# Attention layer with a pipelined FFN: each pair's second product moves behind the next pair's first product, and the split of the hidden values becomes a step of its own

**Trace summary.** How to read it: one execution, slowest core, us unless ns; L and a number is a source line. 1 busy time by engine, 2 the same in 40 slices (tenths; PEclk the granted TensorE clock), 3 DMA queues, 4 the chain that set the end, 5 groups by cost and what they waited for, 6 DMA issues and landing times.

```text
span 1801.9 us, 36811 instructions
## 1 busy us (share of the span) xinstructions
PE 1543.0 (86%) x13056; PEld 1266.0 (70%) x13056; DVE 1131.1 (63%) x3828; ACT 1033.3 (57%) x2674; POOL 152.1 (8%) x107
## 2 busy tenths in 40 slices
PE   4474889998988999898988999898989999787776
PEld 3353677886877787787877777687878787666664
DVE  6676966757665776667666675757676675642221
ACT  1485766666665675566655666666666675652111
POOL 7232200001010000001000000101000000000000
PEclk9687889999999999999999999999999999999988
DMA  5543345655555565556554566546555564566654
GB/s 196 200 172 141 146 141 187 200 176 200 179 197 166 179 208 188 178 174 203 186 194 160 187 201 200 186 150 205 189 197 188 186 202 174 184 214 220 223 198 153
DMA packets 81244, 334.55 MB, mean 186 GB/s; under 512 B 10256, under 2 KB 10256, under 8 KB 64272
## 3 DMA queue, kind: packets, MB, share of 16 engines
q1 hardware_dynamic: 81040, 331.92, 54.6%
HBM read 306.72 MB, written 25.17 MB: 184 GB/s over the span
## 4 chain that ended last, share of the span: by engine, by line
PE 61%; DVE 16%; ACT 9%; DMA 6%; issue 5%; POOL 1%; SPq 1%; DVEq 0%; ACTq 0%; POOLq 0%
PE bank L200 18%; PE bank L201 16%; PE bank L202 16%; PE bank L374 5%; DVE w_sb L907 4%; DMA out<-rows 4%; DVE w_sb L919 4%; PE bank L388 3%; DVE h_lo L996 3%; ACT h_sb L709 2%; ACT h_hi L715 2%; ACT w_sb L637 1%; ACT w_sb L639 1%; PE bank L408 1%; DMA w_split<-w_ring 1%
## 5 line engine op out<-in xcount | busy, mean ns | idle before, releaser
L996 DVE TENSOR_TENSOR h_lo<-h_sb,h_hi 128x512 fp32r<-128x512 f32 x128 | 103.9, 811 | 363.0 <-ACT h_hi L715 363.0
L200 PE MATMUL bank<-xt_hi,w_ring 128*128 128x256 f32 x1024 | 299.2, 292 | 13.5 <-DVE xt_lo L990 8.1
L201 PE MATMUL bank<-xt_lo,w_ring 128*128 128x256 f32 x1024 | 291.5, 285 | 11.4 <-issue 11.4
L200 PE MATMUL bank<-w_ring,h_hi 128*128 128x512 f32 x512 | 225.1, 440 | 82.7 <-DVE h_lo L996 82.5
L202 PE MATMUL bank<-xt_hi,w_ring 128*128 128x256 f32 x1024 | 291.2, 284 | 0.0
L709 ACT ACTIVATE h_sb<-bank,b_col 128x256 f32<-128x256 f32 x256 | 106.5, 466 | 269.2 <-PE bank L202 269.2
L200 PEld LDWEIGHTS bank<-xt_hi,w_ring 128*128 128x128 f32 x1024 | 196.8, 192 | 26.9 <-issue 18.1
L659 ACT COPY pt_sb<-bank 128x512 f32<-128x512 f32 x192 | 111.2, 579 | 176.4 <-PE bank L388 176.4
L201 PE MATMUL bank<-w_ring,h_hi 128*128 128x512 f32 x512 | 211.5, 413 | 0.0
L202 PE MATMUL bank<-w_ring,h_lo 128*128 128x512 f32 x512 | 210.6, 411 | 0.0
L374 PE MATMUL bank<-qk_sb 32*32 32x256 f32 (+7 forms) x4096 | 177.3, 302 | 34.0 <-DVE m L895 33.6
(11 more groups left out here) (120 smaller groups left out, 3027.2 us busy)
## 6 DMA issues: line engine op xcount, KB each, us to landing
w_ring<-w_split SPq DMA_DIRECT2D x128, 1024.0 KB, 4.9
w_ring<-w_split SPq DMA_DIRECT2D x256, 512.0 KB, 3.8
w_split<-w_ring SPq DMA_DIRECT2D x32, 512.0 KB, 3.8
x_raw<-x_t SPq DMA_DIRECT2D x16, 512.0 KB, 5.9
c_raw<-ctx_t SPq DMA_DIRECT2D x16, 512.0 KB, 6.7
u_sb<-x_rows SPq DMA_DIRECT2D x16, 512.0 KB, 5.3
ring_raw<-w SPq DMA_DIRECT2D x32, 256.0 KB, 3.0
out<-rows SPq DMA_DIRECT2D x16, 512.0 KB, 6.1
```

The source lines that it names most:

```text
L200: nc.tensor.matmul(dst, a_hi, b_hi, start=start, stop=False)
L201: nc.tensor.matmul(dst, a_hi, b_lo, start=False, stop=False)
L996: nc.vector.tensor_tensor(h_lo[:], h_sb[:], h_hi[:].bitcast(F32), ALU.subtract).then_inc(h_lo_ok, 1)
```

**Old kernel.**

- time, median of 3 runs: 1814.94 us (1810.75 to 1817.18)
- the profiled execution: its time, its span: 1804.03 us, 1801.9 us
- PE (TensorE) busy: 1543.0 us, 86% of the span
- DVE busy: 1131.1 us, 63%
- ACT busy: 1033.3 us, 57%
- chain that ended last, by engine: PE 61%, DVE 16%, ACT 9%, DMA 6%, issue 5%
- DVE's idle time ahead of `h_lo` (L996), on ACT's `h_hi` (L715): 363.0 us
- HBM traffic over the span; in 1660 to 1680 us: 184 GB/s; 249 GB/s
- load of a W1 pair (1024 KB) and of a W2 tile (512 KB), issue to landing: 4.9 us, 3.8 us
- TensorE's granted clock: 700 to 1000 us; 1720 to 1740 us: 0.97; 0.83

**Reference program.**

```python
def proj(x, W, b):
    return (x @ W.T + b).reshape(B, S, H, dk).transpose(0, 2, 1, 3)
q, k, v = proj(query, Wk, bk), proj(key, Wk, bk), proj(values, Wv, bv)
scores = einsum('bhqd,bhkd->bhqk', q, k) / sqrt(dk)
allow = tril(ones((S, S), bool))
scores_ = softmax(where(allow, scores, NEG)) * allow
distcum, disttotal = cumsum(scores_, -1), sum(scores_, -1, keepdims=True)
dist_scores = sqrt(clip((disttotal - distcum) * abs(i - j), 0, None))
total_effect = clip(exp(dist_scores * -softplus(gammas)), 1e-5, 1e5)
attn = softmax(where(allow, scores * total_effect, NEG))
concat = einsum('bhqk,bhkd->bhqd', attn, v).transpose(0, 2, 1, 3).reshape(B, S, D)
x = layer_norm(query + concat @ Wo.T + bo, ln1_w, ln1_b)
ff = relu(x @ W1.T + b1) @ W2.T + b2          # the FFN: 512 -> 2048 -> 512
out = layer_norm(x + ff, ln2_w, ln2_b)
```

**Patch.** PE now runs `hidden(p + 1)` ahead of `add_hidden(p)`: within a step the calls of `add_hidden` move one place back among the calls of `hidden`, and the last pair that is begun in a step is added in the next. On ACT the copy to `h_hi` leaves `relu` and becomes `hidden_high`, which is called after other work; it waits, as before, for the second product of the pair before (`y_step`). DVE's `hidden_low` follows at new places. SP's list of weight loads is put into the same order. Buffers, arithmetic and the number of instructions of the engines' work stay as they are.

```diff
@@ -262,6 +258,20 @@
             def w2_tile(f):
                 sp.dma_start(w_ring[:, 4 + f % 2].bitcast(F32).rearrange("p n m -> p (n m)"),
                              w2_split[f]).then_inc(w2_in[f % 2], 16)
+
+            def w1_behind(b, p):
+
+                g = NP * b + p
+                if not (isinstance(g, int) and g + 2 >= NP * B):
+                    sp.wait_ge(h_mm, g + 1)
+                    w1_pair((p + 2) % NP)
+
+            def w2_behind(b, p):
+                g = NP * b + p
+                if not (isinstance(g, int) and g + 1 >= NP * B):
+                    for r in range(2):
+                        sp.wait_ge(y_step, 2 * g + r + 1)
+                        w2_tile((2 * p + 2 + r) % FT)
 
             raw_weight(0, wk_raw, wk)
             x_in(0)
...
@@ -309,17 +319,17 @@
                         w1_pair(1)
                         w2_tile(0)
                         w2_tile(1)
-                    b, ps = pairs(i, c)
-                    if older if c == 3 else ffn:
-                        for p in ps:
-                            g = NP * b + p
-                            if not (isinstance(g, int) and g + 2 >= NP * B):
-                                sp.wait_ge(h_mm, g + 1)
-                                w1_pair((p + 2) % NP)
-                            if not (isinstance(g, int) and g + 1 >= NP * B):
-                                for r in range(2):
-                                    sp.wait_ge(y_step, 2 * g + r + 1)
-                                    w2_tile((2 * p + 2 + r) % FT)
+                    if c == 3:
+                        if ffn:
+                            w2_behind(i - 3, NP - 1)
+                        if older:
+                            w1_behind(i - 2, 0)
+                            w1_behind(i - 2, 1)
+                            w2_behind(i - 2, 0)
+                    elif ffn:
+                        for p in (2 + 2 * c, 3 + 2 * c):
+                            w1_behind(i - 3, p)
+                            w2_behind(i - 3, p - 1)
                     if c == 1 and done:
                         sp.wait_ge(out_ok, RT * (i - 4) + RT)
                         alone(sp)
...
@@ -470,7 +480,7 @@
                 if last:
                     transposes(i - 1, 0, 2)
                 if ffn:
-                    add_hidden(i - 3, 2)
+                    add_hidden(i - 3, 1)
                 if now:
                     scores(i, 0, 1)
                 if ffn:
...
@@ -544,14 +554,18 @@
                     scores(i, 2, 0)
                 if last:
                     transposes(i - 1, 2, 2)
+                if ffn:
+                    add_hidden(i - 3, 5)
+                if last:
                     attend(i - 1, 1 - slot, 2)
                 if now:
                     scores(i, 2, 1)
                 if ffn:
+                    hidden(i - 3, 7)
+                if now:
+                    scores(i, 2, 2)
+                if ffn:
                     add_hidden(i - 3, 6)
-                    hidden(i - 3, 7)
-                if now:
-                    scores(i, 2, 2)
                 if older:
                     turn_rows(i - 2, slot, 0)
 
...
@@ -576,18 +590,16 @@
                     pe.wait_ge(qk_ok, NQ * i + 4)
                     queries_keys(i + 1, 0)
                 if older:
+                    hidden(i - 2, 1)
+                if last:
+                    attend(i - 1, 1 - slot, 3)
+                if older:
                     add_hidden(i - 2, 0)
-                if last:
-                    attend(i - 1, 1 - slot, 3)
-                if older:
-                    hidden(i - 2, 1)
                 if ahead:
                     pe.wait_ge(qk_ok, NQ * i + 5)
                     values(i + 1, 0)
                 if now:
                     scores(i, 3, 2)
-                if older:
-                    add_hidden(i - 2, 1)
 
             pe.wait_ge(wk_lo_ok, 1)
             pe.wait_ge(const_ok, CONSTS)
...
@@ -709,6 +721,9 @@
                     e = nc.scalar.activation(h_sb[:, r], h_bank[:, S * r:S * r + S], ACT.Relu,
                                              bias=b1_col[:, 2 * p + r:2 * p + r + 1])
                 e.then_inc(h_ok, 1)
+
+            def hidden_high(i, p):
+                g = NP * i + p
                 act.wait_ge(h_ok, g + 1)
                 if p > 0 or not first(i):
                     act.wait_ge(y_step, 2 * g)
...
@@ -738,6 +753,9 @@
                 if last:
                     turned(i - 1, 0, 2)
                     second_exp(i - 1, 1, 1)
+                if ffn:
+                    hidden_high(i - 3, 2)
+                if last:
                     effect(i - 1, 3)
                 if ffn:
                     relu(i - 3, 3)
...
@@ -806,23 +832,28 @@
 
                 if last:
                     turned(i - 1, 3, 0)
+                if ffn:
+                    hidden_high(i - 3, 7)
+                if older:
+                    rows_high(i - 2, 1)
                 if now:
                     first_exp(i, 2)
-                if older:
-                    rows_high(i - 2, 1)
-                if last:
+                if last:
+                    turned(i - 1, 3, 1)
                     concat_high(i - 1, 2)
-                    turned(i - 1, 3, 1)
                 if now:
                     second_exp(i, 0, 0)
                 if older:
                     relu(i - 2, 0)
+                    hidden_high(i - 2, 0)
                 if last:
                     turned(i - 1, 3, 2)
                 if ahead:
                     qk_copy(i + 1, 0)
                 if now:
                     second_exp(i, 0, 1)
+                if older:
+                    relu(i - 2, 1)
                 if last:
                     reciprocals(i - 1, 3)
                 if now:
...
@@ -1026,32 +1057,32 @@
                     concat_low(i - 2, 3)
                 if last:
                     totals(i - 1, 0)
+                if ffn:
+                    hidden_low(i - 3, 1)
                 if done:
                     finish_rows(i - 4, slot)
+                if now:
+                    mask_scores(i, 0, 0)
+                if last:
+                    running_sums(i - 1, 3)
+                if now:
+                    mask_scores(i, 0, 1)
+                if last:
+                    decayed_scores(i - 1, 2)
                 if ffn:
                     hidden_low(i - 3, 2)
-                if now:
-                    mask_scores(i, 0, 0)
...
```

More of the change, by code:

```diff
@@ L222, in alone @@
             engine.sem_inc(carried)
-        def pairs(i, c):
-            return (i - 2, (0, 1)) if c == 3 else (i - 3, (2 + 2 * c, 3 + 2 * c))
         block = whole.enter_context(nc.Block())
@@ L490, in step @@
                 if ffn:
-                    add_hidden(i - 3, 3)
+                    add_hidden(i - 3, 2)
                 if last:
@@ L509, in step @@
                 if ffn:
-                    add_hidden(i - 3, 4)
+                    add_hidden(i - 3, 3)
                 if now:
@@ L530, in step @@
                 if ffn:
-                    add_hidden(i - 3, 5)
+                    add_hidden(i - 3, 4)
                 if last:
@@ L550, in step @@
                 if ffn:
-                    add_hidden(i - 3, 6)
                     hidden(i - 3, 7)
@@ L554, in step @@
                     scores(i, 2, 2)
+                if ffn:
+                    add_hidden(i - 3, 6)
                 if older:
@@ L562, in step @@
                     scores(i, 3, 0)
-                if ffn:
-                    add_hidden(i - 3, 7)
                 if older:
@@ L570, in step @@
                     scores(i, 3, 1)
+                if ffn:
+                    add_hidden(i - 3, 7)
                 if older:
@@ L578, in step @@
                 if older:
-                    add_hidden(i - 2, 0)
+                    hidden(i - 2, 1)
                 if last:
@@ L582, in step @@
                 if older:
-                    hidden(i - 2, 1)
+                    add_hidden(i - 2, 0)
                 if ahead:
@@ L755, in step @@
                 if ffn:
+                    hidden_high(i - 3, 3)
                     relu(i - 3, 4)
@@ L764, in step @@
                     second_exp(i - 1, 2, 1)
+                if ffn:
+                    hidden_high(i - 3, 4)
                 if now:
@@ L782, in step @@
                     deviation1(i - 2)
+                if ffn:
+                    hidden_high(i - 3, 5)
                 if now:
@@ L794, in step @@
                     second_exp(i - 1, 3, 1)
+                if ffn:
+                    hidden_high(i - 3, 6)
+                if last:
                     reciprocals(i - 1, 2)
@@ L832, in step @@
                 if older:
-                    relu(i - 2, 1)
+                    hidden_high(i - 2, 1)
                 if ahead:
@@ L1028, in step @@
                     totals(i - 1, 0)
+                if ffn:
+                    hidden_low(i - 3, 1)
```

(30 more changed lines are left out.)

**Estimate beforehand.** The prediction took PE to bound the kernel, losing time to waits for h_lo. It kept about 26 us where all stages run and 25 us in the tail, 51 us in sum, from 1815 to 1764 us, range 1738 to 1792 us.

**After the run.** Run time went down by 6.8%.

The changed kernel takes 1692.26 us (median of 4 runs, 1686.94 to 1692.78) where the kernel before took 1813.97 us beside it: a ratio of 0.9322, 95% interval 0.9297 to 0.9348, 122 us less. The forecast was 1764 us, with 1738 us as the lower end of its range. The direction was right; the gain is more than twice as large as forecast.

The account below looks back on a forecast made before the run.

Parts of the forecast that it names:

- PE bounds the kernel: Whole kernel: PE holds 61% of the chain of waits and is busy in 86% of the span.
- it waits for the low part of the hidden values: PE idles for h_lo: 46.8 us ahead of the second product where all stages run, 35.7 us in the tail.
- The new order puts relu under the second product of the pair before, and both splits under the next first product.: In the tail, relu, high copy and low part, about 1.9 us of PE's idle time per pair, fall under other products.
- The most that the new order can free directly is the 82.5 us of those waits: Whole kernel: h_lo waits of 46.8 and 35.7 us cap the direct gain at 82.5 us; 51 us of it kept.
- Where all stages run, 26 us: All stages at work: ACT's list holds the high copy longer, pt_sb waits grow, so 55% of 46.8 us is kept.
- In the tail, 25 us: Tail: 2.1 MB of weights take 8.4 us at 249 GB/s against a 9.74 us pair; 25 of 35.7 us kept.
- The way to the other side: All stages: attention chain through ACT 3 us longer in 13 steps, 39 us against 25, about 1829 us; slower: chance 0.05.

**Why the change was worth twice the forecast.**

The main cause: in the old order each pair's way through the engines (relu on ACT, copy to `h_hi` on ACT, `h_lo` on DVE) stood open between the pair's two products on PE, and in the new order the next pair's first product covers it. PE's waits for `h_lo` fell from 82.5 us to 8.1 us. The test is the copy to `h_hi` made twice: 0.65 us more on this way cost the kernel before 34 us (ratio 1.0190) and the changed kernel nothing measurable (0.9335 against 0.9322). Between the profiled executions, 1801.9 and 1689.0 us long, PE's idle time fell by 76.8 us and its busy time by 36.1 us.

Point by point:

**PE bounds the kernel, and it waits for the low part of the hidden values.** Right.

**The new order puts relu under the second product of the pair before, and both splits under the next first product.** Right, as far as the waits for `h_lo` and the doubled copy show. No run separated PE's order from the new places on the lists of ACT, DVE and SP.

**The most that the new order can free directly is the 82.5 us of those waits, and 51 us of them are kept.** The idle time stayed under that ceiling, but 76.8 us of it went and not 51 us. What failed is the sum: it kept too little of the waits, and it put PE's busy time at nothing, which fell by 36.1 us for the same matmuls. So it gave 51 us where the span fell by 112.9 us. The granted clock can account for most of the busy time. It was 0.939 in the mean before and 0.953 after; the share withheld is 110 us of 1801.9 and 79 us of 1689.0, so some 30 us is an estimate of the most that the clock gave back.

**Where all stages run, 26 us, since the `pt_sb` waits should grow.** This is the step that failed most, and its reason was wrong. Up to the last two stages the gain was 78.0 us, 54.0 us of idle and 24.0 us of busy time. The eleven full batches gave 60.3 us of it: 29.6 us of `h_lo`, 23.8 us of `pt_sb` that didn't grow but vanished, less 16.3 us that `xt_lo` took, with small rows 40.4 us of waits (41.7 us as span less busy time), and 18.6 us of busy time. ACT's list hardly stalled at the later high copy. It got a new wait in front of relu, for DVE to be through with the one `h_sb`, but PE's waits for `pt_sb` didn't come of it. ACT's waits in the eleven batches of the changed kernel:

```profile
ACT h_sb L721 <- DVE h_lo L1027: 80.5, 33, 5.5
...
ACT h_hi L730 <- PE bank L202: 4.4, 22, 0.3
```

In the kernel before relu waited there for PE alone:

```profile
ACT h_sb L709 <- PE bank L202: 117.1, 48, 5.1
```

The stretch around the store of the rows shows how DVE's part fits. DVE in the kernel before (start, length, what, idle before and its releaser):

```profile
816.41 1.42 DVE L984 SCALAR_TENSOR_TENSOR rows<-u_sb,rstd,l1b_bc 128x512 f32<-128x512 f32 x2 [7.92 <-DMA out<-rows]
817.74 2.57 DVE L907 TENSOR_TENSOR_SCAN w_sb<-carry,w_sb 128x1160 f32<-128x1160 f32 x1
...
824.16 0.68 DVE L996 TENSOR_TENSOR h_lo<-h_sb,h_hi 128x512 fp32r<-128x512 f32 x1
```

and PE beside it:

```profile
824.97 0.49 PE L200 MATMUL bank<-w_ring,h_hi 128*128 128x512 f32 x1 [2.83 <-DVE h_lo L996]
```

DVE in the changed kernel, one batch later in its own count:

```profile
877.71 0.69 DVE L1027 TENSOR_TENSOR h_lo<-h_sb,h_hi 128x512 fp32r<-128x512 f32 x1 [2.21 <-ACT h_hi L730]
882.47 1.42 DVE L1015 SCALAR_TENSOR_TENSOR rows<-u_sb,rstd,l1b_bc 128x512 f32<-128x512 f32 x2 [4.06 <-DMA out<-rows]
```

Before, the low part stood behind the stop, the scan and its followers, and PE lost 2.83 us to it. After, a low part is made inside the stop, which is why the row of the stop shows 4 us instead of 8. The wait for the store is no cheaper for the kernel: with the store issued earlier, so that DVE doesn't wait for it, the kernel before gained 1.95% and the changed kernel 2.1%. The forecast never looked at this wait. It is not the cause of the measured gain, since without it on both sides the change is still worth a ratio of 0.931.

Which single wait deserves the credit can't be read from the rows. With one second product put back behind the attention's product, 17.0 us of waits for `pt_sb` returned and the kernel was not slower (0.9285). The sum of PE's waits in the eleven batches goes with the time: 83.5 us before, 43.1 us after, and 41.5 us in that run. Of the 18.6 us of busy time in this stretch the clock explains some 12 us, an estimate from the share withheld (3% of 1117.94 us before, 2% of 1057.65 us after); the rest stays open.

**In the tail, 25 us, because the weights' loads allow a pair no less than 8.4 us at the 249 GB/s seen there.** The last two stages gave 34.9 us. Their idle time fell by 22.8 us, near the forecast, but by luck, since the reason was wrong; the 12.0 us of busy time were not in the sum. The 249 GB/s was what the old kernel asked for and no ceiling: the same loads ran at 281 GB/s in the next to last stage, and six pairs of the last stage, from relu to relu, took 6.9 us each (41.53 / 6) at 288 GB/s, where six of the kernel before took 9.5 us each (56.93 / 6) at 214 GB/s. The windows of these six pairs, first the kernel before, then the changed one:

```profile
1730.83:1787.76 56.93, 43.11 (x216) 36.62 (x216) 6.80 (x10) 8.73 (x18) 0.00 (x0) 0.85 0.65 214
```

```profile
1628.62:1670.15 41.53, 34.76 (x217) 30.65 (x216) 6.80 (x10) 9.14 (x21) 0.00 (x0) 1.00 0.82 288
```

The Trainium skill, HBM Reference, Specifications (TRN2), gives about 358 GB/s per core as effective, and more for a core that streams alone. The trace's 288 GB/s lies under that and doesn't contradict it. The loads did become the first wait of the tail, as the forecast said, but with 14.7 us in all. A piece of the chain of waits there shows one such load (start, length, what):

```profile
1630.01 5.42 DMA w_ring<-w_split
```

**What the forecast left out: the clock.** In the six pairs above the granted clock rose from 0.85 to 1.00, and over the whole last stage from 0.82 to 0.88. Of the 15.4 us that the six pairs became shorter, 8.35 us are busy time for the same work (43.11 to 34.76) and 7.05 us idle time. With the order left as it was, 16 useless transposes in PE's stop ahead of each of the last 14 second products raised the clock of the last stage to 0.96 and shortened it by 11.3 us, and the kernel by 0.5%. After the 4.51 us stop that ends at 1699.94 us the chain of the kernel before shows pieces of 0.43 us for each pass of 512 columns, and of 0.23 us later in the stage:

```profile
1702.44 0.43 PE bank L202
1702.86 0.33 PE bank L200
1703.20 0.23 PE bank L201
```

The Trainium skill, TensorE: Matmul & The Clock Gate, Part 1, says that the array runs throttled by default and activity releases it. The trace agrees. So part of the tail's gain came from steadier work and not from the waits themselves. How much of the last stage's 19.8 us hangs on the clock alone no run separated; its busy time fell by 9.9 us (71.16 to 61.23).

**The way to the other side**, an attention chain 3 us longer in each batch that would outweigh the tail, did not happen: the full batches became 5.5 us shorter (101.6 to 96.1).

**What to carry to other kernels.**

Where an in-order engine that bounds the kernel makes A(p), then waits for other engines, then makes B(p), put A(p+1) between them, and look at all of the engine's waits in a stretch and at its busy time at the clock that it has around stops, not only at the one row that names the chain. A transfer rate seen in a kernel that waits for something else is demand and no ceiling. Doubling one short operation of a suspected chain in both kernels tells cheaply whether that chain is open or covered (its cost in us is not the number of waits times the length, as the clock and the other waits move too), and moving a store tells whether a large idle row is a second, independent loss.

**What the runs showed of the hardware.**

Work that nobody needs made the kernel faster: 16 transposes ahead of each of the last 14 second products, 144 more PE instructions in the last stage, brought its clock from 0.82 to 0.96 and its median pass of 512 columns from 534 to 394 ns. The whole kernel took 0.5% less (ratio 0.9948, 0.9922 to 0.9973). With a second copy to `h_hi` of 0.6 us for each pair on ACT, the profiled execution of the kernel before showed 25.8 us more busy time of PE for the same matmuls, at a mean granted clock of 0.926 against 0.939. Waits can be exchanged for each other without any change of the time that can be measured, as `pt_sb` for `xt_lo` and `h_lo`.
